# Causal attention and a small mixture of experts: bulk transfers held back until a shift's rows have landed, projection products gathered at the ends of turns

**Trace summary.** The page is one execution under the profiler, slowest core; times in us unless marked ns, Lnnn a source line. Parts: engine busy times, 40 slices in busy tenths (PEclk is TensorE's granted clock), DMA queues, the critical chain, the costliest instruction groups (busy, mean ns, idle before and its releaser), DMA issues.

```text
span 640.1 us, 13993 instructions
## 1 busy us (share of the span) xinstructions
PE 585.1 (91%) x5424; PEld 286.0 (45%) x5424; DVE 419.5 (66%) x677; ACT 371.2 (58%) x790; POOL 89.0 (14%) x157
## 2 busy tenths in 40 slices
PE   7788599899999988799999999999999999999967
PEld 4445255454445444344444444444444434343444
DVE  2567366868666677977786797676577777820145
ACT  1103233356546654377777777688676766879632
POOL 1000000302031220001101101102111111212142
PEclk7969658899999999999999999999999999999999
DMA  6694833432343601010010010010010000000010
GB/s 195 161 179 157 125 93 95 134 113 69 103 144 68 112 19 37 3 45 1 11 37 1 11 37 1 10 38 1 2 46 2 18 2 19 1 3 18 1 42 33
DMA packets 22911, 34.99 MB, mean 55 GB/s; under 512 B 3800, under 2 KB 10840, under 8 KB 22712
## 3 DMA queue, kind: packets, MB, share of 16 engines
q1 hardware_dynamic: 20940, 31.73, 19.5%
q10 hardware_dynamic: 1908, 2.38, 1.9%
HBM read 23.34 MB, written 11.80 MB: 55 GB/s over the span
## 4 chain that ended last, share of the span: by engine, by line
PE 61%; DVE 13%; ACT 3%; issue 2%; POOL 2%; DMA 0%; DVEq 0%; ACTq 0%; POOLq 0%
PE bank L1177 18%; PE bank L1157 12%; DVE part_max L930 9%; PE bank L1130 9%; PE bank L1237 4%; PE bank L1255 4%; PE bank L1152 3%; PE bank L1211 2%; PE bank L1091 2%; PE bank L1126 2%; ACT probs L794 2%; PE bank L1227 1%; PE bank L1101 1%; PE bank L1248 1%; PE bank L1193 1%
## 5 line engine op out<-in xcount | busy, mean ns | idle before, releaser
L930 DVE TENSOR_REDUCE part_max<-bank 128x2 f32<-128x1024 f32 (+3 forms) x309 | 322.0, 1067 | 102.7 <-PE bank L1130 100.6
L794 ACT ACTIVATE probs<-bank 128x512 f32<-128x512 f32 (+1 forms) x576 | 297.3, 573 | 109.0 <-PE bank L1157 96.0
L1177 PE MATMUL bank<-probs,vt 128*17 128x256 f32 (+1 forms) x2432 | 175.6, 367 | 3.0 <-ACT yT_sb L817 2.9
L1157 PE MATMUL bank<-qaug,kaug 54*128 54x512 f32 (+3 forms) x640 | 146.8, 460 | 1.1 <-DVE part_max L930 0.3
L1130 PE MATMUL bank<-kaug,qaug 52*128 52x512 f32 (+3 forms) x640 | 133.4, 420 | 9.8 <-DVE part_max L930 3.8
L1157 PEld LDWEIGHTS bank<-qaug,kaug 54*128 54x128 f32 x640 | 62.3, 189 | 69.1 <-issue 38.6
L1130 PEld LDWEIGHTS bank<-kaug,qaug 52*128 52x128 f32 x640 | 65.1, 193 | 24.3 <-DVE part_max L930 10.2
L1177 PEld LDWEIGHTS bank<-probs,vt 128*17 128x17 f32 x2432 | 42.4, 96 | 74.8 <-issue 53.7
L1126 PE MATMUL bank<-halves_sb 64*128 64x128 bf16 x512 | 38.9, 230 | 10.9 <-DVE part_max L930 8.0
L1152 PE MATMUL bank<-halves_sb 64*128 64x128 bf16 x512 | 37.9, 227 | 10.9 <-DMA qaug<-shift_rows 6.4
L1091 PE MATMUL bank<-hT,wqkv_sb 128*128 128x512 f32 x64 | 38.6, 743 | 2.0 <-ACT hT L769 2.0
(11 more groups left out here) (135 smaller groups left out, 442.0 us busy)
## 6 DMA issues: line engine op xcount, KB each, us to landing
qk_parts<-stage SPq DMA_DIRECT2D x16, 512.0 KB, 3.3
kaug<-qk_parts SPq DMA_DIRECT2D x42, 128.0 KB, 4.2
qaug<-qk_parts SPq DMA_DIRECT2D x72, 64.0 KB
work_sb<-x SPq DMA_DIRECT2D x14, 128.0 KB, 2.2
out<-work_sb SPq DMA_DIRECT2D x14, 128.0 KB, 1.7
xin<-x SPq DMA_DIRECT2D x3, 512.0 KB, 4.4
vt<-wmod SPq DMA_DIRECT2D x2, 512.0 KB, 3.6
wqkv_sb<-wqkv SPq DMA_DIRECT2D x1, 768.0 KB, 7.5
```

The source lines that it names most:

```text
L794: act.activation(probs[:, at + par, 0:w], bank[:, BANK["scores", m + par, 0], 0:w], ACT.Exp, scale=SCALE).then_inc(exp_done, 1)
L930: ins = dve.tensor_reduce(part_max[:, n % 2, :, SUBS * pr + s, c], bank[:, first:first + 2, 0:w], AX.X, ALU.max)
L1157: ins = pe.matmul(bank[:, BANK[name, m + par, 0], col:col + w], kaug[rows, 2 * g + pr, TOK * kb:TOK * (kb + 1)], qaug[rows, 2 * g + pr, TO ...
L1177: ins = pe.matmul(bank[32 * hh:32 * hh + VC, ACC, query:query + w], vt[:, kb, GROUP * g + hh, :], probs[:, GROUP * (chunk % RING_CHUNKS) + ...
```

**Starting point.**

- time, median of 3 runs: 640.59 us (637.28 to 641.53)
- profiled execution: time, span: 641.92 us, 640.1 us
- mean granted TensorE clock: 0.96 of full
- TensorE busy: 585.1 us (91%)
- VectorE busy: 419.5 us (66%)
- ScalarE busy: 371.2 us (58%)
- GpSimd busy: 89.0 us (14%)
- chain that ended last, by engine: PE 61%; DVE 13%; ACT 3%; issue 2%
- bytes moved by transfers: 34.99 MB

**Task.**

```python
h = _layernorm(x) * (1 + ca) + sa
qkv = jnp.einsum('bsd,de->bse', h, W_qkv)          # q, k, v to 16 heads of 16
attn = jnp.einsum('bhqd,bhkd->bhqk', q, k) / math.sqrt(HEAD_DIM)
attn = attn + alibi_bias(seq_len, N_HEADS)[None] + causal_mask(seq_len)[None, None]
attn = jax.nn.softmax(attn, axis=-1)
x = x + ga * jnp.einsum('bsd,de->bse', (attn @ v by heads), W_o)
h = _layernorm(x) * (1 + cb) + sb
x = x + gb * ffn(h)                                 # 8 experts, 2 chosen, LoRA
```

**Modification.** The second tile's rows of constants (`hop_rows(1)`) and the third tile's input (`xin`) are loaded ahead of the list, and no longer in slots 0 and 6. A new step "rows" lets SyncE wait until the shift rows of turn n have landed: the stores of tile 1 stand behind those of turn 0, the first gathers of tile 1's keys behind those of turn 1, the last three behind those of turn 2, and what follows slot 16 behind those of turn 3. Pacing by slots begins with turn 2. Tile 1's value products move from ahead of turn 0's scores to its last slot. Tile 2's transposes and q and k products stand in slots 9, 10, 11, 11, 17 and 17, and its value products in slot 23, twice; before, they stood in slots 11, 13, 15, 17, 19, 21, and 23 and 25. Tile 3 keeps its slots. The list of loads keeps its entries from slot 12 on.

```diff
         at = PROJECTION_AT[t]
-        gap = PROJECTION_STEP
-        steps = [("ln stats", 0, 0), ("rstd1", 0, 0), ("ln apply", 0, 1)]
+        steps = [("ln stats", 0, at[0]), ("rstd1", 0, at[0]), ("ln apply", 0, at[0] + 1)]
         for c in range(CH):
-            steps += [("tr", c, 2 + c * gap), ("modulate", c, 3 + c * gap)]
+            steps += [("tr", c, at[1 + c]), ("modulate", c, at[1 + c] + 1)]
         for j in range(2 * CH):
-            k = 2 + (2 + j) * gap
+            k = at[3 + j]
             steps += [("qk", j, k), ("split", j, k + 1), ("store", j, k + 1)]
         for b in range(2):
-            k = 2 + (6 + b) * gap
-            steps += [("v", b, k), ("v out", b, k + 1)]
+            steps += [("v", b, at[7 + b]), ("v out", b, at[7 + b] + 1)]
...
-PROJECTION_AT, PROJECTION_STEP = {2: 9, 3: slots_before(4) + 8}, 2
+PROJECTION_AT = {2: (7, 9, 10, 11, 11, 17, 17, 23, 23), 3: tuple(slots_before(4) + 8 + k for k in (0, 2, 4, 6, 8, 10, 12, 14, 16))}
...
-LOADS = [(0, ("store", 1, 0)), (1, ("store", 1, 1)), (1, ("store", 1, 2)), (1, ("store", 1, 3)), (0, ("hop", 1, 0)),
-         (4, ("gather k", 1, 0)), (5, ("gather k", 1, 1)), (6, ("gather k", 1, 2)), (7, ("gather k", 1, 3)),
-         (7, ("gather k", 1, 4)), (9, ("gather k", 1, 5)), (6, ("load", 0, 0)), (12, ("load", 1, 0)),
...
+LOADS = [(0, ("rows", 0, 0)), (0, ("store", 1, 0)), (0, ("store", 1, 1)), (0, ("store", 1, 2)), (0, ("store", 1, 3)),
+         (4, ("rows", 1, 0)), (5, ("gather k", 1, 0)), (5, ("gather k", 1, 1)), (6, ("gather k", 1, 2)),
+         (10, ("rows", 2, 0)), (10, ("gather k", 1, 3)), (11, ("gather k", 1, 4)), (11, ("gather k", 1, 5)),
+         (16, ("rows", 3, 0)), (12, ("load", 1, 0)), (13, ("load", 2, 0)), (15, ("columns", 1, 0)), (17, ("gates", 0, 0)), (16, ("load", 3, 0)), (17, ("load", 4, 0)),
...
     for b in range(2):
-        steps += [("v", 1, b), ("v out", 1, b)]
+        side[5] = side.get(5, []) + [("v", 1, b)]
+        side[6] = [("v out", 1, b)] + side.get(6, [])
...
-            if any(step[0] in PACED for step in here):
+            if turn > 1 and any(step[0] in PACED for step in here):
...
             alibi_q_rows(0, 0, PAIRS, alibi_in[0])
+            hop_rows(1)
+            sp.wait_ge(hT_psum, CH)
+            sp.dma_start(xin[:, 0, :, :], x_t[2]).then_inc(x_in[2], 16)
...
-                elif name == "hop":
-                    hop_rows(n)
-                elif name == "load" and n == 0:
-                    sp.wait_ge(hT_psum, CH)
-                    sp.dma_start(xin[:, 0, :, :], x_t[2]).then_inc(x_in[2], 16)
+                elif name == "rows":
+
+                    sp.wait_ge(shift_in[n % 2], 32 * (n // 2 + 1))
```

More of the change, by code:

```diff
@@ L138, in beside @@
         at = PROJECTION_AT[t]
-        gap = PROJECTION_STEP
-        steps = [("ln stats", 0, 0), ("rstd1", 0, 0), ("ln apply", 0, 1)]
+        steps = [("ln stats", 0, at[0]), ("rstd1", 0, at[0]), ("ln apply", 0, at[0] + 1)]
         for c in range(CH):
-            steps += [("tr", c, 2 + c * gap), ("modulate", c, 3 + c * gap)]
+            steps += [("tr", c, at[1 + c]), ("modulate", c, at[1 + c] + 1)]
         for j in range(2 * CH):
-            k = 2 + (2 + j) * gap
+            k = at[3 + j]
             steps += [("qk", j, k), ("split", j, k + 1), ("store", j, k + 1)]
         for b in range(2):
-            k = 2 + (6 + b) * gap
-            steps += [("v", b, k), ("v out", b, k + 1)]
+            steps += [("v", b, at[7 + b]), ("v out", b, at[7 + b] + 1)]
         for name, a, k in steps:
-            by.setdefault(at + k, []).append((name, t, a))
+            by.setdefault(k, []).append((name, t, a))
         for i in range(6):
@@ L153, in beside @@
     return by
-PROJECTION_AT, PROJECTION_STEP = {2: 9, 3: slots_before(4) + 8}, 2
+PROJECTION_AT = {2: (7, 9, 10, 11, 11, 17, 17, 23, 23), 3: tuple(slots_before(4) + 8 + k for k in (0, 2, 4, 6, 8, 10, 12, 14, 16))}
 KEYS_AT, KEYS_GAP = {2: 39, 3: 52}, 2
-LOADS = [(0, ("store", 1, 0)), (1, ("store", 1, 1)), (1, ("store", 1, 2)), (1, ("store", 1, 3)), (0, ("hop", 1, 0)),
-         (4, ("gather k", 1, 0)), (5, ("gather k", 1, 1)), (6, ("gather k", 1, 2)), (7, ("gather k", 1, 3)),
-         (7, ("gather k", 1, 4)), (9, ("gather k", 1, 5)), (6, ("load", 0, 0)), (12, ("load", 1, 0)),
-         (13, ("load", 2, 0)), (15, ("columns", 1, 0)), (17, ("gates", 0, 0)), (16, ("load", 3, 0)), (17, ("load", 4, 0)),
+LOADS = [(0, ("rows", 0, 0)), (0, ("store", 1, 0)), (0, ("store", 1, 1)), (0, ("store", 1, 2)), (0, ("store", 1, 3)),
+         (4, ("rows", 1, 0)), (5, ("gather k", 1, 0)), (5, ("gather k", 1, 1)), (6, ("gather k", 1, 2)),
+         (10, ("rows", 2, 0)), (10, ("gather k", 1, 3)), (11, ("gather k", 1, 4)), (11, ("gather k", 1, 5)),
+         (16, ("rows", 3, 0)), (12, ("load", 1, 0)), (13, ("load", 2, 0)), (15, ("columns", 1, 0)), (17, ("gates", 0, 0)), (16, ("load", 3, 0)), (17, ("load", 4, 0)),
          (18, ("load", 5, 0)), (19, ("load", 6, 0)), (22, ("weights", 0, 0)), (30, ("load", 7, 0)), (34, ("load", 8, 0)),
          (27, ("load", 9, 0))]
-PACED = ("load", "hop", "store", "gather k")
+PACED = ("load", "store", "gather k")
 COLD = 4
```

**Estimate beforehand.** Bound: a small transfer in the first four turns, TensorE nearly always busy from about 130 us. Won 6.4 and some 6 us, 12.5 at most; less 3.5 and 1 leaves about 8: 632.5 us, range 626.5 to 639.

**Effect.** Change in run time: +0.68%.

The changed kernel takes 644.34 us (median of 9 executions, 641.75 to 647.17), the kernel before 640.66 us (637.20 to 643.46) beside it: a ratio of 1.0068, with a 95% interval of 1.0036 to 1.0101. It is slower by 0.7%, where 632.5 us was forecast. Timed a second time, the same two took 646.09 and 642.28 us (ratio 1.0062, 1.0029 to 1.0095).

A forecast was written before the change was run, and what follows sets the result against it.

The forecast's parts named there:

- what is won in the first four turns shows in the end almost one for one: Behind about 130 us: TensorE nearly always busy, its work left alone, so the early gain of about 8 us stays.
- The early sum, 8 us: First four turns: at most 12.5 us won, less a wait of some 3.5 us and perhaps 1 us on VectorE.
- the 6.4 us wait for turn 1's shift rows: Ahead of turn 1: TensorE's wait for a small transfer goes away, as value products of 3.72 us stand there; 6.4 us won.
- turn 1 starts at about 67.2 us: End of turn 0: turn 1's scores can start at about 67.2 us, with turn 0 taking 11.9 us at full clock.
- turn 4's first scan then waits for its queries: Turn 4's first scan: reached at 77 us, queries land at about 80.5 behind turn 2's rows; some 3.5 us given back.
- turn 1 then runs at full clock: Turn 1: if the clock stays full, it takes 12 us instead of 18; some 6 us won.
- The 1 us for paired splits on VectorE: VectorE: paired splits may cost another 1 us of the early gain.
- The forecast way to a slower kernel: Turn 4's query wait grows to 6.4 us, half clock for two turns: 6 us more, 647 us; over 1% slower 0.05.

The follow-up runs named there:

- the fill: 52 products that add zero put into turns 6 and 7: added to the changed kernel 653.80 us, added to the kernel before 652.42 us.

**Why the prediction was wrong.**

**The main cause.** The step that failed is the first: that what is won in the first four turns shows in the end almost one for one, since TensorE is nearly always busy behind them and that work is left alone. The work was left alone, its clock was not. ScalarE copies the sums of each turn once, so these copies mark the same work in both kernels. In two of three profiles of the changed kernel the first four turns, up to turn 3's copy, won 4.5 and 3.4 us, and between 230 and 275 us TensorE's clock fell three times from 2.4 to 1.2 GHz, which it did in neither of two profiles of the kernel before. The work from turn 3's copy to turn 15's took 469.7 and 469.3 us instead of 464.9. In the first of them turns 6 and 7 took 73.6 instead of 68.7 us, and turns 8 to 15 the same in both kernels (327.9 and 327.8 us); then the tail, where the clock fell too, took 37.1 instead of 34.3 us. In the third profile the falls came early: turn 3's copy was 1.9 us later than before the change, and nothing was won at all. Per profile that makes +3.0, +0.9 and +1.8 us of span, against +3.7 us between the medians. The first profile's +3.0, where -8 was forecast, splits into 3.5 us that were not won early, 4.7 us lost behind turn 3's copy and 2.8 us lost in the tail.

**The later falls and when the work runs.** The kernel before with 2.1 us of discarded products ahead of turn 3's copy shows the same three falls in its one profile, and 469.8 us for the same work. The changed kernel with 1.4 us of them shows none in one profile, 464.7 us, in an execution of 639.05 us, and one fall in another, 466.4 us. In the two profiles of the changed kernel with late falls and in the delayed kernel before, the first fall comes 29.2 to 29.4 us behind turn 5's copy, so at the same place of the work. With products that add zero in turns 6 and 7, so that TensorE is busy for 47.5 instead of 44.1 us from 228 to 280 us, both kernels keep full clock there in their one profile each and take the same 473.4 and 473.5 us.

**Why this stretch.** From 228 to 280 us TensorE of the kernel before is busy for 44.1 of 52 us, at full clock, and waits often and briefly, never longer than 1.0 us. Around the changed kernel's first fall, at 233.8 us, both kernels have the same waits in the same work (timeline, the wait in brackets). The kernel before:

```profile
233.42 0.50 PE L1130 MATMUL bank<-kaug,qaug 52*128 52x512 f32 x2 [0.36 <-ACT probs L794]
...
236.57 0.49 PE L1130 MATMUL bank<-kaug,qaug 52*128 52x512 f32 x2 [0.67 <-DVE part_max L934]
...
239.09 0.50 PE L1130 MATMUL bank<-kaug,qaug 52*128 52x512 f32 x2 [0.63 <-ACT probs L794]
```

The changed kernel:

```profile
228.72 0.50 PE L1132 MATMUL bank<-kaug,qaug 52*128 52x512 f32 x2 [0.36 <-ACT probs L796]
...
231.86 0.50 PE L1132 MATMUL bank<-kaug,qaug 52*128 52x512 f32 x2 [0.67 <-DVE part_max L936]
...
234.39 0.80 PE L1132 MATMUL bank<-kaug,qaug 52*128 52x512 f32 x2 [0.63 <-ACT probs L796]
```

From turn 5's copy to this fall every wait of TensorE has the same length in both kernels to 0.01 us and comes 4.70 us earlier in the changed one. So the fall needs no long wait, and the change did not bring it by other work or other waits in this stretch: what differs is when the stretch runs. The Trainium skill ("TensorE: Matmul & The Clock Gate", section "A second HAM failure mode: psum-queue depth-cycling") tells of a kernel in which frequent short idle times between groups of products, while it cycles through banks, make the clock go down and up. The changed kernel's trace agrees, with three falls in this stretch and no wait above 1.0 us there; the kernel before kept full clock with the same waits around this place, so they alone do not decide it.

**The early sum, 8 us, was too high.** Its parts:

- That the 6.4 us wait for turn 1's shift rows goes away was right: no such wait is left.
- That turn 1 starts at about 67.2 us was wrong: it started at 70.84. Turn 0 started 3.2 us earlier, as the value products no longer stood ahead of it, but TensorE came to it from scans, with a wait of 0.94 us just ahead of turn 0 and one of 0.66 us behind its first scores; the clock fell at 52.9 us, stayed low until 63.1, and turn 0 took 15.0 us instead of 11.9. So the half clock came in turn 0 instead of turn 1. In the third profile it stayed until 68.7 us. That the missing value products brought this fall is likely, but they were not moved alone.
- That turn 4's first scan then waits for its queries was right, with 3.5 us forecast and 4.5, 4.5 and 3.8 us measured. The eight key transfers ahead of them, with the wait for turn 2's rows among them, held the queue from 69.08 to 79.86 us. That the size came out so near is partly luck: TensorE reached the scan at 81.9 us, not 77, and ran it at 86.4, where the queries were forecast at 80.5.
- That turn 1 then runs at full clock was half right: the clock fell again during that wait, and was low from 83.6 to 90.4 us.
- The 1 us for paired splits on VectorE was not seen apart.

**The side.** The forecast way to a slower kernel was this wait growing to 6.4 us and dropping the clock for two turns. The clock was the right suspect, but the sum held no later stretch, and a range that began at 626.5 us and ended at 639 had no room for a clock that takes the win back.

**What stays open.** Seven of the 19 timed executions of the changed kernel took 647 us or more, more than any profile of it, and the medians of the changed kernel with 1.4 us of added products and with the fill (648.8 and 653.8 us) lie 8 to 10 us above their executions whose profiles show full clock from 130 us to the end of turn 15 (639.05 and 646.06 us). Where those lost their time was not seen. So the profiles show where single executions lose time, and the medians do not confirm that a delay or a fill takes the loss out: with 4.65 us added the changed kernel took 649.73 us, about its own time and the added work, and the two filled kernels took the same time. Three of 13 executions of the kernel before, timed beside the delayed ones, took 648.9 us or more as well. Which part of the change decides the early pattern of the clock was not tried alone.

**What to carry to other kernels.**

Here the same stretch, with the same short waits and TensorE busy for 44.1 of 52 us, kept its full clock in one kernel and not in another, and in single profiles a delay of 1 or 2 us went with a loss or a gain of some 5 us. Before a gain upstream is carried to the end, look in the profile for stretches with many short waits downstream, and look at the granted clock of several executions of both kernels. When dense products are moved to fill the place of one wait, look also at the stretch that they leave: here the clock fell in it.

**What the runs showed that was not expected.**

Adding work went with one faster execution and with slower ones by several times the work. The best execution with 1.4 us added to the changed kernel took 639.05 us, where its own 19 took 641.75 us or more, though the median of the ten was 648.78 us. 2.1 us of products cost the kernel before 7.5 us in the median.

The early falls seem to set where the later work stands. In both profiles of the kernel before, turn 5's copy comes 88.1 and 87.9 us behind the last early rise of the clock (121.1 and 121.3 us), in the two alike profiles of the changed kernel 114.1 and 113.9 us (90.4 and 91.7 us), although the clock's first falls differ by up to 1.3 us between these profiles. Measured like this, the added products move the later work by about their own length: with 2.1 us of them it stands 90.3 us behind the rise in the kernel before, and the falls come; with 1.4 us of them 115.3 us in the changed kernel, and no fall comes. These are single profiles, so it is a lead and not shown. The Trainium skill ("TensorE: Matmul & The Clock Gate", section "What's actually happening") says that what watches TensorE's activity runs freely and does not start anew with a kernel, so that the same kernel runs a different number of products at the low clock from run to run. These traces agree in that the low stretches differ between executions of one kernel: the first fall in turn 0 of the changed kernel came at 52.9, 54.2 and 51.6 us.
